# Output projection and feed forward as seven block products instead of eight, with activations turned by transposing DMAs

## The diff under test

The token block of a stage and the weights of a column block are each split in 2 x 2. Seven products of sums of these blocks give the four output blocks (Strassen), where eight products of the plain blocks did so before. A product has 4 token tiles, 16 contraction tiles and 256 columns, so the two large products take 32 x 7 x 64 = 14336 matmuls of 256 columns in place of 8192 of 512. They go through a ring of three pairs of PSUM banks. VectorE forms five weight sums per column block (`b_form`) and five activation sums per stage (`a_form`), and adds the products into f32 tiles (`evac`); ScalarE copies the first products out (`keep`).

The turning on TensorE and its copies are gone. Normalized rows go to DRAM (`s_yn`), and four transposing DMAs of 512 rows by 2048 features (2 MB) bring them back turned for each feed forward stage; they are issued in the last column block of the stage before. The gate's matmuls stay and are placed after the fifth product of that block and after the first product of the new stage. Part of the norm's arithmetic moves from VectorE to ScalarE. Loads, stores and weight layout follow. The attention is unchanged.

The diff, cut to its core:

```diff
+PO = [5, 3, 1, 7, 4, 6, 2]
+JD = {3: 0, 1: 1, 7: 2, 4: 3, 6: 4, 2: 5}
+JA = {5: 0, 3: 1, 4: 2}
+NCP = 32
+
+AM = [{5: 4, 3: 0, 1: 5, 7: 1, 6: 3, 4: 2, 2: 6}]
+for _ in range(3):
+    m = AM[-1]
+    AM.append({3: m[5], 7: m[3], 4: m[1], 6: m[7], 5: m[4], 1: m[6], 2: m[2]})
+
+BR = [dict(s22=0, s12=1, n1=4, s11=5, n2=2, s21=3)]
+for _ in range(NCP - 1):
+    m = BR[-1]
+    BR.append(dict(s22=m["n1"], s12=m["n2"], n1=m["s22"], s11=m["s21"], s21=m["s12"], n2=m["s11"]))
+B_OF = {5: "s22", 3: "n1", 1: "n2", 7: "s22", 4: "s21", 6: "s12", 2: "s11"}
+NORM_AT = [6, 11, 17, 23, 28, 34, 40, 46]
...
+            def yn_load(n, unit, r0):
+                kb = int(n[1]) - 1
+                sp.dma_start_transpose(
+                    out=FA[unit], in_=s_yn.ap()[r0:r0 + 512, 2048 * kb:2048 * kb + 2048]
+                ).then_inc(a_ld[n], 16)
...
+            def a_load(hs, n):
+                unit = AM[hs][{"11": 3, "12": 7, "22": 4, "21": 6}[n]]
+                blk2 = 512 if n[0] == "2" else 0
+                if hs == 1:
+                    at_load(n, unit, 0, 16, 1024 + blk2)
+                else:
+                    sp.wait_ge(yn_st, 16 * (8 * (hs - 2) + (8 if blk2 else 4)))
+                    yn_load(n, unit, 1024 * (hs - 2) + blk2)
...
+            for C in range(NCP):
+                hs = C // 8
+                last = C % 8 == 7
+                for p in range(7):
+                    sp.wait_ge(c_pe, done(C, p))
+                    if C + 1 < NCP and p in (1, 2, 4, 5):
+                        b_load(C + 1, {1: "s22", 2: "s12", 4: "s11", 5: "s21"}[p])
+                    if last and hs < 3 and p < 4:
...
-            def turn(g, tt):
-                if tt == 0 and g == 0:
-                    pe.wait_ge(o_ac, 2 * 64)
-                if tt == 0 and g == 1:
-                    pe.wait_ge(f_dv, 64)
-                pe.wait_ge(yn_dv, 8 * g + tt + 1)
-                for grp in range(4):
-                    done = 2 * (8 * g + tt) + grp // 2
-                    if 8 * g + tt >= 1:
-                        if grp % 2 == 0:
-                            pe.wait_ge(t2_ac, done - 1)
-                        else:
-                            pe.wait_ge(t2_dv, done - 1)
-                    for k in range(8):
-                        kt = 8 * grp + k
-                        mm = pe.transpose(pbt[4 + grp][:, 128 * k:128 * k + 128],
-                                          BT[:, tt, kt * 128:kt * 128 + 128], ident[:])
-                    mm.then_inc(t2_pe, 1)
...
+            def product(C, p):
+                code = PO[p]
+                hs = C // 8
+                a, b = FA[AM[hs][code]], BS[BR[C][B_OF[code]]]
+                i = C - 16
+                inputs(C, p)
+                moe = hs >= 2 and code in (5, 7, 6, 2)
+                if moe:
+                    if code == 5:
+                        pe.wait_ge(b2_ld[i % 2], 16 * (i // 2 + 1))
+                        w = B2R[i % 2][:, 256:512]
+                    elif code == 2:
+                        w = B2R[i % 2][:, 0:256]
+                    else:
+                        pe.wait_ge(b2s_dv, i + 1)
+                        w = B2S[i % 2]
+                for tt in range(4):
+                    if tt % 2 == 0:
+                        free(C, p, tt // 2)
+                    out = psum(C, p, tt // 2)[:, tt % 2, :]
+                    for k in range(16):
+                        mm = pe.matmul(out, a[:, k, 128 * tt:128 * tt + 128], b[:, 256 * k:256 * k + 256],
+                                       start=(k == 0), stop=(k == 15 and not moe))
+                    if moe:
+                        h0 = 0 if code in (5, 7) else 512
+                        if C % 8 == 0 and code in (5, 6):
+                            pe.wait_ge(t3_ac, 2 * (hs - 2) + (1 if code == 5 else 2))
+                        mm = pe.matmul(out, HWT[:, h0 + 128 * tt:h0 + 128 * tt + 128], w,
+                                       start=False, stop=True)
+                    if tt % 2:
+                        mm.then_inc(c_pe, 1)
...
+                    if c == 7 and hs in (1, 2) and p == 4:
+                        gate(hs + 1, 0)
+                    if c == 7 and hs in (1, 2) and p == 6:
+                        turn_hw(2 * hs - 1)
+                    if c == 0 and hs >= 2 and p == 0:
+                        gate(hs, 1)
+                    if c == 0 and hs >= 2 and p == 2:
+                        turn_hw(2 * hs - 2)
...
+            def keep(C, p):
+                code = PO[p]
+                T = {5: T5, 3: T3, 4: T4}[code]
+                for h in range(2):
+                    ac.wait_ge(c_pe, 2 * (7 * C + p) + h + 1)
+                    if C >= 1:
+                        ac.wait_ge(e_dv, e_cnt(C - 1, 4 if code == 5 else 2, h))
...
+            def b_form(C, code):
+                r = BR[C]
+                v.drain()
+                s22, s12, s11, s21 = BS[r["s22"]], BS[r["s12"]], BS[r["s11"]], BS[r["s21"]]
+                if code == 3:
+                    v.wait_ge(b_ld["s22"], 16 * (C + 1))
+                    v.wait_ge(b_ld["s12"], 16 * (C + 1))
+                    if C >= 1:
+                        v.wait_ge(c_pe, done(C - 1, 3))
+                    op = v.tensor_tensor(BS[r["n1"]], s12, s22, op=OP.subtract)
+                elif code == 1:
+                    v.wait_ge(b_ld["s11"], 16 * (C + 1))
+                    if C >= 1:
+                        v.wait_ge(c_pe, done(C - 1, 6))
+                    op = v.tensor_tensor(BS[r["n2"]], s11, s22, op=OP.add)
+                elif code == 7:
+                    v.wait_ge(b_ld["s21"], 16 * (C + 1))
+                    v.wait_ge(c_pe, done(C, 0))
+                    op = v.tensor_tensor(s22, s21, s22, op=OP.add)
+                elif code == 4:
+                    op = v.tensor_tensor(s21, s21, s11, op=OP.subtract)
+                else:
+                    op = v.tensor_tensor(s12, s12, s11, op=OP.add)
+                op.then_inc(bf_dv, 1)
+
+            def a_form(hs, code):
+                m = AM[hs]
+                a11, a22, a12, a21 = FF[m[3]], FF[m[4]], FF[m[7]], FF[m[6]]
+                need = 32 + 16 * hs
+                v.drain()
+                if code == 5:
+                    v.wait_ge(a_ld["11"], need)
+                    v.wait_ge(a_ld["12"], need)
+                    if hs >= 1:
+                        v.wait_ge(c_pe, done(8 * hs - 1, 4))
+                    out, x, y, op = FF[m[5]], a11, a12, OP.add
+                elif code == 1:
...
+                    m = psum(C, p, h)
+                    if code in (3, 4) and not ffn:
+                        v.wait_ge(t_ac, t_cnt(C, code, h))
+                    else:
+                        v.wait_ge(c_pe, 2 * (7 * C + p) + h + 1)
+                    if code == 3 and not ffn:
+                        if C >= 1:
+                            v.wait_ge(a_st[2 * h], 16 * C)
+                            v.wait_ge(a_st[2 * h + 1], 16 * C)
+                        v.wait_ge(t_ac, t_cnt(C, 5, h))
+                        v.tensor_tensor(AST2[h][:, :, 256:512], T3[h], T5[h], op=OP.add).then_inc(e_dv, 1)
+                    elif code == 3:
+                        v.tensor_tensor(T3[h], m, bias[1], op=OP.add).then_inc(e_dv, 1)
+                    elif code == 1:
+                        v.wait_ge(t_ac, t_cnt(C, 5 if ffn else 3, h))
+                        v.tensor_tensor(T5[h], m, T5[h], op=OP.subtract)
+                        v.tensor_tensor(T3[h], m, T3[h], op=OP.add).then_inc(e_dv, 1)
+                    elif code == 7:
+                        v.tensor_tensor(T5[h], m, T5[h], op=OP.add).then_inc(e_dv, 1)
+                    elif code == 6:
+                        v.tensor_tensor(T3[h], m, T3[h], op=OP.add).then_inc(e_dv, 1)
+                    elif code == 4 and not ffn:
+                        v.tensor_tensor(AST2[h][:, :, 0:256], T4[h], T5[h], op=OP.add).then_inc(e_dv, 1)
+                    elif code == 4:
+                        v.tensor_tensor(T4[h], m, bias[0], op=OP.add)
+                    elif code == 2:
+                        if C >= 1:
...
```

More of the change, by code:

```diff
@@ L88, with done, e_cnt, t_cnt @@
 NROPE = len(ROPE_IDX)
+PO = [5, 3, 1, 7, 4, 6, 2]
[12 more added lines that the diff above has]
+NORM_AT = [6, 11, 17, 23, 28, 34, 40, 46]
+FIN_AT = [6 + 3 * u for u in range(16)]
+def done(C, p):
+    return 2 * (7 * C + p + 1)
+def e_cnt(C, code, h):
+    return 2 * (6 * C + JD[code]) + h + 1
+def t_cnt(C, code, h):
+    if C < 16:
+        return 6 * C + 2 * JA[code] + h + 1
+    return 96 + 2 * (C - 16) + h + 1
 def p_col(r, j):
@@ L250, in build_nc @@
[L250 to L260, removed]
+        T5, T3, T4 = ([XREG[:, o + 1024 * h:o + 1024 * h + 1024].bitcast(F32)
+                       .rearrange("p (t f) -> p t f", t=2) for h in range(2)] for o in (0, 2048, 4096))
@@ new lines, in build_nc @@
+        GT = XREG[:, 16304:16312].bitcast(F32)
+        GS = XREG[:, 16312:16320].bitcast(F32)
+        GI = XREG[:, 16320:16328].bitcast(F32)
```

(135 more changed lines are left out.)

741 lines of the change are left out of this document (348 added, 393 removed).

## The program it belongs to

```python
# x: (2, 8192, 4096); ln = layer norm without gain
x = x + ln(attention(ln(x)) @ Wo.T)        # sliding-window attention, 32 heads of 128
xf = ln(x)                                 # per token, 4096 features
base = xf @ W_base.T + b_base              # 4096 x 4096
gate = softmax(xf @ W_gate.T)              # 8 experts
thr = sigmoid(xf @ W_thr + b_thr) * 0.125
w = max(gate - thr, 0), divided by its sum (1 where that is 0)
moe = sum over experts of w * (xf @ A_w.T) @ B_w.T * 2    # rank 16 each
x = x + ln(base + moe)
```

## Baseline

| what | value |
|---|---|
| median of 3 runs (range) | 3444.66 us (3440.63 to 3450.64) |
| span of the profiled execution, slowest core | 3445.0 us |
| spans of the 8 cores | 3436.5 to 3445.0 us |
| PE busy | 3253.0 us (94%) |
| VectorE busy | 1551.7 us (45%) |
| ScalarE busy | 955.9 us (28%) |
| matmuls of 512 columns, projection (L591) | 4096, 886.3 us |
| matmuls of 512 columns, feed forward (L646) | 4096, 905.3 us |
| share of TensorE in the chain that ended last | 89% |

### Its profile

One profiled execution on the slowest core, in us unless ns is written; L12 is line 12 of the kernel. 1 busy time (PEld: TensorE's weight loads), 2 busy tenths in 40 slices (PEclk: granted clock), 3 DMA queues, 4 the chain that ended last, 5 costly groups with the idle time before them and its releaser, 6 DMA issues.

```text
span 3445.0 us, 55760 instructions; the slowest of 8 cores (3436.5 to 3445.0 us)
## 1 busy us (share of the span) xinstructions
PE 3253.0 (94%) x19504; PEld 1686.0 (49%) x19504; DVE 1551.7 (45%) x4306; ACT 955.9 (28%) x1738; POOL 79.3 (2%) x156
## 2 busy tenths in 40 slices
PE   2899999999999999889999999999999998999992
PEld 2655555555555555444444444445544446444441
DVE  5846766666666666521101054302346223132337
ACT  2535666666666666411101010102100002000000
POOL 1000000000000000000000000000000000000000
PEclk9999999999999999999999999999999999999996
DMA  9818667556666655474233576622566332335359
GB/s 163 147 19 110 98 93 115 88 88 105 99 96 94 110 88 88 88 261 129 86 104 98 152 212 168 168 92 80 169 168 170 112 101 76 124 126 173 126 174 289
DMA packets 125550, 434.96 MB, mean 126 GB/s; under 512 B 14432, under 2 KB 57440, under 8 KB 106848
## 3 DMA queue, kind: packets, MB, share of 16 engines
q0 software_dynamic: 15744, 144.79, 28.8%
q1 hardware_dynamic: 109536, 286.62, 25.7%
HBM read 483.85 MB, written 159.38 MB: 187 GB/s over the span
## 4 chain that ended last, share of the span: by engine, by line
PE 89%; DVE 4%; DMA 4%; DVEq 1%; issue 1%; ACT 0%; SPq 0%; ACTq 0%; POOLq 0%
PE pb L591 26%; PE pb L474 26%; PE pb L646 24%; PE pb L562 5%; PE pb L546 3%; DVE stx L827 2%; DMA y<-XREG 2%; DMA XREG<-ss_in 1%; PE pb L627 1%; PE pb L614 1%; PE pb L540 1%; PE pb L542 1%; PE pb L572 1%; PE pb L655 1%; DVE XREG L1045 1%
## 5 line engine op out<-in xcount | busy, mean ns | idle before, releaser
L474 PE MATMUL pb<-BIG,WREG 128*128 128x512 bf16 x4256 | 1089.1, 381 | 4.5 <-DMA WREG<-wq 4.5
L646 PE MATMUL pb<-WREG,BIG 128*128 128x512 bf16 x4096 | 905.3, 379 | 1.3 <-ACT XREG L790 1.3
L591 PE MATMUL pb<-WREG,BIG 128*128 128x512 bf16 x4096 | 886.3, 380 | 1.0 <-DVE WREG L935 1.0
L591 PEld LDWEIGHTS pb<-WREG,BIG 128*128 128x128 bf16 x4096 | 401.2, 98 | 485.8 <-issue 4.0
L646 PEld LDWEIGHTS pb<-WREG,BIG 128*128 128x128 bf16 x4096 | 400.6, 98 | 484.0 <-issue 1.6
L474 PEld LDWEIGHTS pb<-BIG,WREG 128*128 128x128 bf16 x4256 | 397.2, 98 | 343.0 <-issue 11.4
L746 ACT ACTIVATE WREG<-pb 128x512 bf16<-128x512 f32 x704 | 415.4, 599 | 295.5 <-PE pb L546 226.2
L977 DVE BATCH_NORM_STATS2 XREG<-XREG 128x6 f32<-128x512 bf16 x128 | 88.4, 694 | 704.0 <-ACT XREG L776 703.9
L756 ACT COPY XREG<-pb 128x387 f32<-128x387 f32 x512 | 246.5, 482 | 152.9 <-PE pb L562 149.2
L562 PEld LDWEIGHTS pb<-XREG,WREG 128*128 128x128 bf16 x3072 | 221.5, 98 | 115.0 <-issue 5.5
L776 ACT CAST XREG<-pb 128x512 bf16<-128x512 f32 x128 | 74.9, 585 | 728.3 <-PE pb L591 727.0
(11 more groups left out here) (101 smaller groups left out, 1885.2 us busy)
## 6 DMA issues: line engine op xcount, KB each, us to landing
WREG<-s_w SPq DMA_DIRECT2D x256, 512.0 KB, 3.9
WREG<-wq POOLq DMA_DIRECT2D x32, 1024.0 KB, 12.2
s_w<-wo POOLq DMA_DIRECT2D x32, 1024.0 KB, 24.7
s_w<-wb POOLq DMA_DIRECT2D x32, 1024.0 KB, 24.3
y<-XREG SPq DMA_DIRECT2D x64, 512.0 KB, 5.3
BIG<-xin POOLq DMA_DIRECT2D x20, 1024.0 KB, 62.7
s_at<-WREG SPq DMA_DIRECT2D x128, 128.0 KB, 7.4
BIG<-s_at SPq DMA_DIRECT2D x16, 1024.0 KB, 17.3
```

Of the source, the lines that this page charges most:

```text
L474: mm = pe.matmul(bank[:], lhs[:, kt * 128:kt * 128 + 128], BT[:, x0:x0 + 4, kt * 128:kt * 128 + 128], start=(kt == 0), stop=(kt == KT - 1))
L591: mm = pe.matmul(pb[tt][:], RR[:, g, 4 * pc + k, 128 * tt:128 * tt + 128], WP[wi % 8][:, 512 * k:512 * k + 512], start=(pc == 0 and k == 0 ...
L646: mm = pe.matmul(pb[tt][:], RR[:, 1, 4 * pc + k, 128 * tt:128 * tt + 128], WP[pc][:, 512 * k:512 * k + 512], start=(pc == 0 and k == 0), s ...
```

## Measured

The kernel now needs 3.4% less time.

The changed kernel takes 3333.74 us (median of 6 runs, 3322.17 to 3785.58) where the kernel before, run beside it, takes 3449.27 us. The ratio is 0.9659, with a 95% interval of 0.9631 to 0.9687: 3.4% less, 116 to 118 us. The forecast was 3215 us, so half of the forecast gain came.

The account below looks back on a forecast made before the run. TensorE was taken to bound the kernel where the change acts. 3445 - 197 - 50 gave about 3198 us; with 15 us put in for both boundaries, the prediction was 3215 us, range 3165 to 3315.

Parts of the forecast that it names:

- TensorE's columns: In the two feed forward projections, 14336 matmuls of 256 columns at 109 ns take 1563 us, 197 us less than before.
- The transposes on TensorE: Turning of activations on TensorE goes, 35.1 us, with 14.9 us of idle time; the sum takes off 50 us.
- It fits, with the ring of three products as slack: VectorE's sums, 28 to 31 us and at times 8 us more, fit in a column block of 49 us.
- Some 15 us were put in for both boundaries: Entering each feed forward half, TensorE may wait for turned blocks loaded from the last column block on; 15 us for both.
- The tail stores the same bytes and stays: After the last matmul, the 55.00 us tail at a DMA share of 0.95 stores the same bytes and stays.
- The strongest way to the other side: Transposing loads several times slower than plain, say 90 us a block: TensorE waits some 140 us per boundary, kernel near 3480 us.
- some 50 us at 35 us: At 35 us per turned block, each boundary into the feed forward would stand still for some 50 us.

## Looking back

### Why the forecast missed

The forecast was 3215 us, with a range of 3165 to 3315 us; the kernel took 3334 us (3326 us where single times are compared with it). The gain comes from TensorE's columns, and this part was forecast right. The change has 14336 matmuls of 256 columns do what 8192 of 512 did. They were put at 109 ns each and took 109.05 ns (2751 in 300.00 us), with the weight loads hidden: 1563 us in place of 1760 us, 197 us less. The transposes on TensorE, 35.1 us, and 14.9 us of waits for them are gone as well; that was not tried alone. That seven products in place of eight are the main cause of the measured gain was shown by computing one of the seven products twice: the kernel then took 3524.45 us, 198 us more than the change's 3326 us, and was slower than before.

The main cause that only half of the forecast arrived is that TensorE now waits for engines that run fixed orders: 86.9 us on core 0, where it waited 15.4 us before. The forecast had left room for about 15 us, so these are 71 us more. Around the waits the clock was low, which the sum of the stages shows as 22 us left over, where it left 7 us before: 15 us more. The tail took 18.2 us more. That is 104 of the 109 us by which core 0 (3314.1 us) lies above what the forecast's terms make of its 3437.4 us (3205 us). Step by step:

- "It fits, with the ring of three products as slack" was said of VectorE's sums, which have the time of three products, held in a ring of PSUM banks, before TensorE must stop. The step failed. The work of a block was sized fairly (218.38 us of work in a full stretch of 300 us is 36 us in 49 us; 28 to 31 us, and at times 8 us more, were forecast). But the five activation sums at each stage's head, 4.4 us each, were in no term, and slack was judged by the average over a block, while VectorE does its work in order and in bursts. At the head of the second stage three activation sums stood ahead of the one weight sum that TensorE needed, and it stood still for 11.8 us; while it waited 12.93 us for input rows of a norm, TensorE lost 8.70 us. With the activation sums cut to an eighth these 11.8 us went, and TensorE's stretch was 34.6 us shorter (ratio 0.9591 to the kernel before, not 0.9659). With the loads of the input rows cut to an eighth the 8.70 us became 1.86 us.
- Some 15 us were put in for both boundaries into the feed forward, and only for slow loads of the turned blocks. The gate alone waited 28.8 us on core 0, and 21.1 to 38.7 us over the eight cores. Mainly it was not the loads of the blocks. The gate's weights share memory with the last normalized tile, so their load is issued only when that tile is stored (at 2296.56 us on core 0), and it takes 19.9 us at the first boundary and 10.7 us at the second. With a 32nd of the weights, loaded early into a place of their own, 30 us went off the kernel (ratio 0.9573 to before, not 0.9659), and 3.1 to 11.5 us of waiting for turned blocks were left. On five cores the trace puts one of the gate's waits down to a turned block; as these went too, the weights' load counts there as well, by its time or by the room it took. Behind the gate TensorE waited twice 6.4 us for its result, which no term held: an activation sum of 4.4 us stands within the gate's arithmetic on VectorE, and with these sums cut the two waits were 2.7 us each.
- "The tail stores the same bytes and stays" failed in its second half. From the last matmul to the end it took 65.3 us on core 0 before the change (65.9 us on core 1; the 55 us of the forecast are only the last part of it) and 83.5 us after. The bytes are the same, but the last four tiles' statistics now come out of one product together, and VectorE computes their scales in four round trips with ScalarE of 5 us each, ahead of the finished tiles; for 15 us the DMA engines stood at 0.19. With VectorE's order alone changed, so that scales and finished tiles alternate, it took 65.3 us again on core 0 and 67.1 us in the median of the eight cores (78.9 us with the change as it is, 62.7 us before it).
- The clock was in no term of the sum. In the 5 us behind a 14.64 us wait its mean was 0.56, near the level of 1.2 GHz, and only then 1.00 again. So a wait costs more than its length: with the activation sums cut, waits fell by 27 us and the stretch of matmuls by 34.6 us; with the gate's weights elsewhere, by 28.5 us and 30.8 us.
- The strongest way to the other side, transposing loads several times slower than plain ones, some 90 us a block, is not what happened. They landed after 9.4 to 32.3 us on core 0, and with plain loads of the same size the spans of core 0 agree (3314.9 and 3314.1 us). The forecast wrote some 140 us of waiting at 90 us a block and some 50 us at 35 us; two blocks less the 28 us of matmuls ahead of the gate give 152 and 42 us. Neither was a term of its sum.

The waits for the gate weights, for the sums and in the tail were each taken away alone (30, 23 and 13 us by the ratios; the 13 us alone lie within the intervals). That the three gains add up was not tried. Nor was it tried how much of the 22 us around the waits is the clock; it is the remainder of a sum.

### What to carry to other kernels

A scheme with fewer products pays here because a matmul of 256 columns costs half of one of 512, weight load included (109.05 and 214.8 ns here); check that number first. Then look at the orders and not at the busy shares: on an engine that runs in order, what counts is the longest burst or wait that stands ahead of an operand that TensorE needs, against the depth of the ring. A buffer that two uses share puts the second one's load behind the first one's last store; look for such pairs where a stage begins. Its load then also runs beside what else the stage's start needs. Where a chain's steps are pinned to places in another engine's program, loading faster shortens waits within it (8.70 us became 1.86 us) but doesn't make it end earlier against that engine.

### What the hardware showed

Issuing a transposing DMA held the sync queue long. On core 0 the trace gives the eight of them (issue least, median, most in ns; then landing):

```profile
L342 SPq DMA_TRANSPOSE BIG<-s_yn x8: 7407/12848/27260, 2274.1 to 2790.8; - x8
...
DMA to landing us min/median/max: 9.4/16.1/32.3
```

At the place of the first, where a transposing issue took 9.41 us, the plain gather of the same size took 0.38 us; further on, where more loads were under way, a plain one took up to 21.7 us as well. So only part of this is the form. Weight loads stand behind them in the queue, and VectorE waited 22.4 us for two of these weight blocks on core 0, the longer time 12.0 us. With plain loads in place of the transposing ones it was 20.5 us, and with the gate's weights elsewhere 3.3 us. The first of these waits ended 1.4 us after TensorE's own wait for the gate's weights, and TensorE did not stand still for it.

On cores 6 and 7 of the profiled execution the granted clock stood at 0.81 at the head of the first stage, neither its level of 1.2 nor that of 2.4 GHz. On core 6 every window of 25 us from 1525 to 1650 us was like this one, at 129.5 ns a matmul without a gap, and five windows of 1 us within it show 0.81 as well, so it is not a mean of two levels:

```profile
1550.00:1575.00 25.00, 25.00 (x193) 20.72 (x191) 8.73 (x11) 1.76 (x3) 0.00 (x0) 0.81 0.23 72
```

Core 0 had 1.00 and 232 matmuls in the same window. Over these 125 us it cost core 6 about 20 us (an estimate: 129.5 ns a matmul in place of 109.05 ns), of the 30.6 us by which its stretch of matmuls is longer than core 0's. No cause of it was looked for.
